# Expert layer: all experts' downward weights split once into resident parts, weight loads moved into the stage, and another order of splits, product and rows

**Profile.** The page is one execution under the profiler, slowest core; times in us unless marked ns, Lnnn a source line. Parts: engine busy times, 40 slices in busy tenths (PEclk is TensorE's granted clock), DMA queues, the critical chain, the costliest instruction groups (busy, mean ns, idle before and its releaser), DMA issues. The chain is left out here.

```text
span 2432.5 us, 39946 instructions
## 1 busy us (share of the span) xinstructions
PE 1853.1 (76%) x11907; PEld 1454.6 (60%) x11907; DVE 1549.7 (64%) x3444; ACT 1195.4 (49%) x3124; POOL 861.2 (35%) x890
## 2 busy tenths in 40 slices
PE   2689998448658679998817838999999957777866
PEld 1566666337546556666616737888888745555553
DVE  6788884347556669887416755666666444666653
ACT  1145554136426425555305627777777422555541
POOL 0123334267635323333246750000000312565641
PEclk6799999679959879999959978999999978898987
DMA  2010001611143000000161120000000003533201
GB/s 75 29 29 26 24 24 35 210 61 44 48 96 63 27 25 18 26 25 25 47 215 47 46 61 14 27 13 13 13 22 1 27 24 85 119 53 46 35 1 42
DMA packets 103276, 113.06 MB, mean 46 GB/s; under 512 B 12740, under 2 KB 80488, under 8 KB 103144
## 3 DMA queue, kind: packets, MB, share of 16 engines
q1 hardware_dynamic: 100072, 103.06, 16.3%
q0 software_dynamic: 3072, 8.39, 1.1%
HBM read 79.83 MB, written 23.20 MB: 42 GB/s over the span
## 5 line engine op out<-in xcount | busy, mean ns | idle before, releaser
L910 POOL TENSOR_TENSOR prob<-prob,share 128x128 f32<-128x128 f32 (+3 forms) x256 | 184.7, 722 | 357.0 <-DVE share L955 356.5
L1867 ACT ACTIVATE prob<-ps,shift 128x256 f32<-128x256 f32 (+3 forms) x384 | 189.5, 501 | 158.1 <-DVE shift L1923 156.6
L1012 ACT ACTIVATE pt_hi<-ps 128x128 fp32r<-128x128 f32 (+3 forms) x256 | 112.6, 440 | 188.5 <-PE ps L1067 188.5
L2034 PE MATMUL ps<-ident,prob 128*128 128x128 f32 x864 | 146.8, 302 | 74.5 <-ACT pt L1877 38.5
L1840 POOL TENSOR_TENSOR prob<-prob,share 128x512 f32<-128x512 f32 (+3 forms) x128 | 139.7, 1095 | 141.7 <-DVE share L1931 140.2
L1923 DVE TENSOR_REDUCE shift<-ps 128x2 f32<-128x512 f32 (+2 forms) x192 | 144.5, 753 | 64.4 <-PE ps L2022 64.0
L1473 DVE TENSOR_TENSOR up_lo<-raw,up_hi 128x1024 fp32r<-128x1024 f32 x92 | 145.7, 1585 | 57.6 <-ACT up_hi L1418 53.3
L1056 PE MATMUL ps<-kt,qt 128*128 (+4 forms) x512 | 182.1, 438 | 0.0
L2258 POOL TENSOR_TENSOR prob<-prob,share 128x512 f32<-128x512 f32 x32 | 35.8, 1119 | 398.4 <-DVE share L2403 398.4
L2034 PEld LDWEIGHTS ps<-ident,prob 128*128 128x128 f32 x864 | 101.3, 152 | 118.1 <-issue 59.8
L37 PE MATMUL ps<-xt_hi,w_hi 128*128 128x512 f32 (+1 forms) x260 | 120.7, 464 | 45.2 <-POOL w_lo L586 13.4
(11 more groups left out here) (427 smaller groups left out, 5676.8 us busy)
## 6 DMA issues: line engine op xcount, KB each, us to landing
raw<-in_L_ffn_w SPq DMA_DIRECT2D x48, 512.0 KB, 10.3
qp<-packs SPq DMA_DIRECT2D x48, 256.0 KB, 8.5
packs<-nat SPq DMA_DIRECT2D x16, 512.0 KB, 12.6
xs<-slots SPq DMA_DIRECT2D x46, 128.0 KB, 2.1
back<-u SPq DMA_DIRECT2D x46, 128.0 KB, 1.7
at<-in_L_ffn_wq SPq DMA_DIRECT2D x32, 128.0 KB, 2.1
vg_hi<-v_hi SPq DMA_DIRECT2D x16, 256.0 KB, 2.7
vg_lo<-v_lo SPq DMA_DIRECT2D x16, 256.0 KB, 2.9
```

What stands on the lines that cost most here:

```text
L910: nc.gpsimd.tensor_tensor(prob[:, d, 0:keys(n)], prob[:, d, 0:keys(n)], share[:, d, :].to_broadcast([P, keys(n)]), ALU.mult).then_inc(p_no ...
L1867: last = A(prob[:, n % RING, e, 0:width], ps[:, SB + 2 * (n % 2) + e, 0:width], ACT.Exp, bias=shift[:, n % RING, e:e + 1], accum_out=total ...
L2034: last = T.transpose(ps[:, TB + e, cols], prob[:, n % RING, e, cols], core.ident[:, :])
```

**Old kernel.**

| what | value |
|---|---|
| time, median of 3 runs | 2423.89 us (2422.0 to 2426.96) |
| profiled execution, its own time | 2434.26 us |
| its span | 2432.5 us |
| TensorE busy (share of span) | 1853.1 us (76%) |
| VectorE busy | 1549.7 us (64%) |
| ScalarE busy | 1195.4 us (49%) |
| GpSimd busy | 861.2 us (35%) |
| first expert stage, first to last product (L1537) | 520.9 to 650.3 us |
| second expert stage, first to last product | 1288.9 to 1419.1 us |

**Reference program.**

```python
E, F, TOPK = (8, 512, 2)
def moe(x, gate_w, w1, w3, w2):
    xt = x.reshape(b * s, d)
    logits = xt @ gate_w
    topv, topi = jax.lax.top_k(logits, TOPK)
    probs = jax.nn.softmax(topv, axis=-1)
    ...
    for e in range(E):
        h = jax.nn.silu(xt @ w1[e]) * (xt @ w3[e])
        out = out + w[:, e:e + 1] * (h @ w2[e])
...
h = hidden_states + attn_out
out = h + moe(rmsnorm(h, norm2_w), gate_w, w1, w3, w2)
```

**Patch.** All of it is in `experts`. The normalising block issues only the gate, the norm row and the weights of expert 0. The other loads are issued by SyncE in the main block, before the first fetch of rows; the downward weights go through one raw buffer, so each of their loads waits until GpSimd has split those before, and the last three are issued during the tiles. GpSimd splits each expert's w2 once (four before the scatter, four after it) into parts for all 8 experts that stay; TensorE reads the tile's expert number itself and picks the part by it. To make room, small tiles of the gate move into `u`, and `xs` and `prod` into `rows`. GpSimd adds the residual before it multiplies the rows by the norm weights. In the tile loop, `rows_hi` and `rows_lo` come ahead of the splits, half of ScalarE's splits come one tile earlier, and TensorE turns the next rows before `rise`.

```diff
@@ load
-            for e in range(E):
-                for i, d in enumerate((w1_d, w3_d)):
-                    sp.dma_start(raw[:, e, i, :].rearrange("p (c f) -> p c f", c=DC),
-                                 d[e].rearrange("(c p) f -> p c f", p=P)).then_inc(weights_in[e], 16)
-                sp.dma_start(raw2[:, e, :].rearrange("p (c d) -> p c d", c=FC),
-                             w2_d[e].rearrange("(c p) d -> p c d", p=P)).then_inc(weights_in[e], 16)
+            load_expert(sp, 0)
+            load_down(sp, 0)
@@ new
+        def load_expert(sp, e):
+            for i, d in enumerate((w1_d, w3_d)):
+                sp.dma_start(raw[:, e, i, :].rearrange("p (c f) -> p c f", c=DC),
+                             d[e].rearrange("(c p) f -> p c f", p=P)).then_inc(weights_in[e], 16)
+
+        def load_down(sp, e):
+            if e:
+                sp.wait_ge(dn_ready, e)
+            sp.dma_start(raw2[:, :].rearrange("p (c d) -> p c d", c=FC),
+                         w2_d[e].rearrange("(c p) d -> p c d", p=P)).then_inc(dn_in, 16)
@@ sync (AT_FIRST = 4)
+            for e in range(1, E):
+                if e == E - 1:
+                    sp.wait_ge(rows_ready, 1)
+                load_expert(sp, e)
+                if e <= AT_FIRST:
+                    load_down(sp, e)
             for k in range(3):
                 fetch(k)
             for k in range(TILES):
+                if k + AT_FIRST + 1 < E:
+                    load_down(sp, k + AT_FIRST + 1)
                 if k + 3 < TILES:
                     fetch(k + 3)
@@ gpsimd
+            G.tensor_tensor(x[:, :, :], x[:, :, :], u[:, :, :], ALU.add).then_inc(residual_added, 1)
             pool.wait_ge(wrow_in, 16)
             G.tensor_tensor(rows[:, :, :], rows[:, :, :], wrow[:, :].unsqueeze(1).to_broadcast([P, NT, D]),
                             ALU.mult).then_inc(rows_ready, 1)
-            G.tensor_tensor(x[:, :, :], x[:, :, :], u[:, :, :], ALU.add).then_inc(residual_added, 1)
...
+            def split_down(e):
+                pool.wait_ge(dn_in, 16 * (e + 1))
+                G.tensor_copy(dn_hi[:, e, :], raw2[:, :]).then_inc(dn_hi_ready, 1)
+                pool.wait_ge(dn_hi_ready, e + 1)
+                G.tensor_tensor(dn_lo[:, e, :], raw2[:, :], dn_hi[:, e, :].bitcast(F32),
                                 ALU.subtract).then_inc(dn_ready, 1)
 
+            for e in range(AT_FIRST):
+                split_down(e)
             pool.wait_ge(rows_ready, 1)
             pool.wait_ge(slots_ready, 1)
...
-            for k in range(TILES):
-                split_down(k)
+            for e in range(AT_FIRST, E):
+                split_down(e)
@@ scalar
+            split_up(1, 0)
             rows_hi(0)
...
                 if k + 1 < TILES:
-                    split_up(k + 1, 0)
+                    rows_hi(k + 1)
+                    split_up(k + 1, 1)
                 if k < TILES:
                     silu(k)
-                if k + 1 < TILES:
-                    split_up(k + 1, 1)
-                    rows_hi(k + 1)
+                if k + 2 < TILES:
+                    split_up(k + 2, 0)
@@ vector
                 if k + 1 < TILES:
+                    rows_lo(k + 1)
                     split_up(k + 1, 0)
                 if k < TILES:
                     product(k)
                 if k + 1 < TILES:
-                    rows_lo(k + 1)
                     split_up(k + 1, 1)
@@ tensor
             def fall(k):
                 pe.wait_ge(h_ready, k + 1)
-                pe.wait_ge(dn_ready, k + 1)
+                pe.wait_ge(dn_ready, min(k + 1, E))
+                if k == 0:
+                    parts = [part[:, 0, :] for part in (dn_hi, dn_lo)]
+                else:
+                    if k == 1:
+                        pe.wait_ge(owner_ready, 1)
+                    e = pe.value_load(owner[0:1, k:k + 1], min_val=0, max_val=E - 1)
+                    parts = [part[:, bass.ds(e, 1), :].rearrange("p a n -> p (a n)") for part in (dn_hi, dn_lo)]
...
+                if k + 1 < TILES:
+                    turn_rows(k + 1)
                 if k < TILES:
                     rise(k)
-                if k + 1 < TILES:
-                    turn_rows(k + 1)
```

**Estimate beforehand.** It took TensorE as the loop's fullest engine, idle waiting for VectorE, and SyncE's weight-load issue as holding the start. 2424 - 30 (loop) - 4 (start) = 2390 us, between 2366 and 2413.

**Outcome.** Change in run time: -1.8%.

The changed kernel takes 2379.91 us (median of 4 runs, 2378.34 to 2385.33); the kernel before, run beside it, 2424.52 us (2422.0 to 2426.96). The ratio is 0.982, with a 95% interval of 0.9801 to 0.9839: 44.6 us less. The profiled spans differ by more, 55.9 us, but 10 us of that lie behind the last changed stage, in code that is the same (from the start of the last product to the end 2432.5 - 1419.1 = 1013.4 us before, 2376.6 - 1373.2 = 1003.4 us after), and about 3 us between the two stages, also in unchanged code. So the medians tell the size, and the traces tell where.

The account below looks back on a forecast made before the run.

Parts of the forecast that it names:

- both places: In each of two expert stages, the start and the loop of 23 tiles, where the change was said to act.
- the loop's term: Tile loop: pitch falls from 5.88 to 5.2 us, 15 us a stage, 30 us in all.
- the second reason: Tile loop: VectorE's product is late also because a split stands ahead of it; no separate size given.
- The 0.3 us: Tile loop: allowance a tile for TensorE reading the owner and addressing twelve multiplications by register; a guess.
- the 4.9 us: Tile loop: TensorE's own work a tile, the 5.88 us pitch without 1.0 us idle waiting for VectorE's product.
- The start of the stage: Before the loop: scatter starts near 488 against 489.7 us; 2 us gained a stage, 4 in all.
- the 19 us: Stage start: block ends near 451 instead of 470.85 us; nearly all given back before the scatter.
- The strongest way to the other side: Loop and start: TensorE's queue held 1.2 us a tile, scatter 4 us later, about 2441 us; chance of slower 0.09.

**Why the prediction was right in its time, and where its terms were off.**

Forecast: 2390 us, 34 us less. Measured: 2379.9 us against 2424.5 us, 44.6 us less. The direction and both places were right; the size of the loop's term was too small, and what it said of the order was wrong for the kernel before.

The main cause, in one sentence: GpSimd's downward splits (its `w2` copies and subtractions) nearly all left the tile loop, and with them the mutual blocking with VectorE's subtractions of weights, so that the pitch, the mean distance between the products of neighbouring tiles, fell from 5.88 to 5.03 us, 18.7 and 19.9 us in the two stages. With the splits gone and the old order kept the pitch is 5.16 us and the time 2388.7 us; with only the loads moved it stays at 5.88 us; with the new order alone it is 5.87 us and the time is that of the kernel before (2425.6 against 2426.0 us). When three GpSimd subtractions a tile, 1.26 us each alone, were put back into the changed kernel and waited for, the pitch rose to 5.72 us and the time to 2418.5 us; with GpSimd only writing to SBUF, also waited for, it stayed at 4.80 us and 2374.8 us. In the run that reads, TensorE waited for GpSimd itself, in the kernel before for VectorE's product; so the run shows what the blocking can cost a loop that needs both engines, and not the same wait again.

- The prediction said that VectorE is late since it splits beside GpSimd's subtractions: right, and stronger than it was put. The two do not merely slow each other. In the kernel with the new order alone VectorE's subtractions ended 1.08 and 1.09 us after GpSimd's, whether they had started 2.1 or 1.4 us before that end. In the changed kernel, where four splits still fall into the first tiles, one ended 1.08 us later as well. The Trainium skill, page "SBUF — State Buffer", section "Who interferes with whom", says that a VectorE instruction with two SBUF inputs contends with a GpSimd instruction that reads SBUF and not with one that only writes it; the section "Summary: rules for kernel authors" says that the second one to issue fully blocks. The traces agree on who contends (VectorE's mean is 2047 ns beside the GpSimd subtractions that the loop waits for, 1221 ns beside GpSimd's pure writes) and mostly on the block; the durations of the two overlap by a part, as told at the end.
- It gave as the second reason that a split stands ahead of the product. For the kernel before this step failed: reordering alone gave nothing, as most of the time that VectorE no longer idled went into blocked subtractions, whose mean rose from 1577 to 2083 ns. With the splits gone the order counts: in the steady part of the first stage the pitch is 4.78 us with the new order and 5.12 with the old. As the new order loses 2.9 us in the first tiles, 0.13 us a tile is left in the mean. In time, 2388.7 against 2379.9 us, the gain is not clear of the noise: the ratios' intervals overlap (0.9820 to 0.9873 and 0.9801 to 0.9839).
- The term that was mis-sized: pitch 5.2 us, 4.9 for TensorE's own work and 0.3 for reading the owner and addressing by register; measured 5.03. The 0.3 us was a guess, and no such cost is seen: between 560 and 620 us TensorE is busy 60.00 of 60 us, and its idle time before the loads for the downward product is 0.5 us in 49. There the tiles are 4.78 us apart, (629.5 - 548.3) / 17, even below the 4.9 us (which came from the idle time of the weight loads, 1.0 us a tile; the matmuls' own row has 18.7 / 23 = 0.8). No run here had a fixed address to compare, so that it costs nothing is read from the trace and not isolated.
- What the prediction did not see: the fetch of rows stands behind a weight load that waits for a split, and one tile takes 8.7 us in the first stage and 8.4 in the second, 3.9 and about 3.6 us more than in the steady part. Without it the pitch over the first stage would have been nearer to 4.85 us, (110.7 - 3.9) / 22, an estimate. It takes the new order to make a hole of it: with the old order the same late fetch is waited for by nobody, and no tile of the first stage takes more than 5.7 us.
- The start of the stage: right, nearly to the number. Foreseen was a scatter start near 488 and 2 us gained a stage; it came at 487.8 and gained 2.0 us. That the 19 us were there to be had is shown by moving the loads alone in the kernel before: the first product came 19.9 us earlier and the time was 2388.4 us, 37.6 us less. That three loads in turn waiting for one buffer gave most of them back is shown by loading these three into empty places in the changed kernel: 2356.7 us, 23 us below the change, with the first product 11 us earlier. The scatter still started 6.6 us later than with the loads moved alone, because the four splits ahead of it slowed VectorE's choice of slots (15.5 us instead of 7.0), which the prediction did not have.
- The strongest way to the other side, a TensorE queue held for 1.2 us a tile, did not come about.

The sum: 18.7 and 19.9 us of loop and about 2 us of start in each stage make 42.6 of the 44.6 us. The rest is within the spread of the runs and has no cause shown. (In the second stage the start's 2.2 us are the 19.3 us by which GpSimd's wait at the block's end is shorter, less the 17.1 us by which the scatter comes later after it.)

**What to carry to other kernels.**

Before work on VectorE and GpSimd is reordered, look at what both read from SBUF at the same time: if an instruction on one ends a constant time after the one on the other, look first for reading work to take away, or to repeat less often; here the order only moved the wait until that was done, and was worth something afterwards. Such blocking set the pace in these runs only where each step of the loop waited for both engines; otherwise the free one fell behind, and it showed up after the loop. It is not confined to the loop either: the same splits slowed small VectorE instructions at the start of the stage. And when a stall is removed, look at what stands next in line: here the loads moved out of a block's end were worth 37.6 us alone and about 4 us with a single staging buffer and four splits put ahead of the scatter.

**What the runs showed that was not expected.**

- An expectation can be met in its total for the wrong reason: four added GpSimd subtractions a tile were to make 2462 us by a pitch of 7.3 us; the time was 2463.3 us, with a pitch of 4.92 us and 48 us of added work left over after the last product. Only the distance between the products told.
- Two quite different orders of the loop had the same pitch, 5.88 and 5.87 us. Added up, two subtractions of VectorE (1.22 us each alone) and GpSimd's copy and subtraction (1.04 and 2.34 us alone) make 5.82 us a tile. That this sum is what both orders ran into is likely, but only argued: beside four added subtractions the same sum, 2.44 us and 2.4 times 1.26 us, came to 5.5 us in 4.92 us of pitch, so a part of each duration does not exclude the other engine.
- The tile that waits for its rows because of a late load takes 3.9 us more, and not all of that is waiting. TensorE stood idle 0.76 us for the late product and 2.41 us for the rows, and then the granted clock, 1.00 until 538.7, was 0.50 from 539.3 to 541.9, the lower of the two levels (1.2 GHz); a multiplication by the upward weights took 0.63 us there instead of 0.39.
